# A gated recurrence with a ternary feed-forward block: float16 halves for input, gate weight and state weights, an unsplit first chunk, and loads issued a chunk sooner

## The chip, the cores and the metric

One core of a Trainium2 chip runs the whole program. The metric is the device time of one execution in microseconds (us), lower is better. Engines: PE (TensorE, matrix products into PSUM banks), DVE (VectorE), ACT (ScalarE), POOL (GpSimd), SP (SyncE, which here only issues transfers). Each engine works through its own list of instructions in order; semaphores join the lists.

## The reference

The input x has 32 sequences of 128 rows of 256 values; `ctx_1024` has the same shape. The first block is a recurrence over the 128 rows, the second is a feed-forward block with weights rounded to -1, 0 and 1.

```python
xh = layernorm(x)                                # q; k = v = ctx_1024
r_t     = decay * r_{t-1} + ctx_t * ctx_t
inp_t   = (xh_t * r_t) @ Wi.T + bi
gate_t  = sigmoid(inp_t @ Wg.T + bg)
blended = gate_t * state_{t-1} + (1 - gate_t) * inp_t
state_t = tanh(blended @ A.T + inp_t @ Bm.T)
out_t   = state_t @ Wo.T + bo
x1 = x  + tanh(g_xattn) * out
h  = relu(layernorm(x1) @ q(W1).T + b1)          # q(W) = clip(round(W / (mean|W| + eps)), -1, 1)
y  = x1 + tanh(g_ffn) * (h @ q(W2).T + b2)
```

## The kernel before, in words

The 128 rows of the sequences are cut into 16 chunks of 8 steps each; a chunk holds 8 steps of 32 sequences, that is 256 columns of activations, kept as two blocks (K = 2) of 128 partitions. Five chunks are in flight: while the recurrence of chunk c runs (`chain`), the input of chunk c+1 is projected (`project`), the rows of chunk c+2 are normalised (`norm`), the output product and residual of chunk c-1 are made (`attend`), the feed-forward block of chunk c-2 runs (`ffn`), and chunk c-3 is stored. Each engine has an order written out by hand: `first`, `second` and `third` for chunks 0, 1 and 2, then `body` for chunks 3 to 15, and after chunk 15 a written end. There is no planner; what an engine does between two steps of the recurrence is what stands between them in its `body`.

One step j of the recurrence goes round three engines. `gated_state` on DVE makes `mix` (L894), the float16 high part `m_hi` (L900), the same product in float32 `m_all` (L901) and the low part `m_lo` (L903). `step` on PE multiplies `m_hi` by both halves of A (L1340, eight products of 32 columns) and `m_lo` by the high half (L1346, four), on top of what `from_inp` had put into `pre_ps`. `tanh_step` on ACT (L585) makes the state, which DVE needs for step j+1. Everything else is placed between the steps.

Of the other work, these names matter. `inp_product` (L1309) on PE, in float32, then `inp_out` (L505) and `inp_high` (L511) on ACT and `inp_low` (L865) on DVE, which split the input into a high and a low part in float32r. `gate_high` and `gate_low` (L1282, L1291) and `from_inp` (L1260) on PE are 12 products each of float32r halves. `gate_out` (L526) on ACT. `normed_t` and `x1_t` on PE transpose the normalised rows. `output_product`, `hidden_product` and `y_product` (L1361, L1388, L1401) are float16 and bfloat16. `residual`, `x1_stats`, `x1_mean` on DVE give POOL's `rstd2_of` and `shift2_of` the statistics; ACT's `x1_apply` (L579) uses them, and PE's `x1_t` transposes what it made. `scan` (L851) on DVE is the running sum r. `add_bo`, `add_x1` and `add_b2` are transfers with addition that POOL issues. `store` and `load_norm` are transfers that SP issues.

The ternary weights are made once, in chunks 1 and 2, in 8 quarters: ACT's `side_sign` (L607) and DVE's `ternary` (L1050) for each. Chunk 0 is special: its state weights are split as Bm and A apart (`bm_hi`, `aw_hi`, `rest`), and its first step is made without `step`, by `from_rest` on the whole chunk. `keep_warm(n)` issues n products of zeros on PE. Its sums are unscaled; later chunks scale the input by a power of two (`unit_of`, L916 to L919) that comes from a running bound (`bound_of` on POOL, `bound_product` on PE, `bound_out` on ACT).

Of the kernel before, what the change touches and what calls it, by code (L numbers as in the profile page):

```python
# [4 lines left out]
def build(nc, x_in, x_rows_in, ctx_in, wsq_in, w1_in, w2_in, cols_in, rows_in, out):  # L5
    f32 = mybir.dt.float32
    f32r = mybir.dt.float32r
# [7 lines left out]
    P = 128  # L15
# [8 lines left out]
    STATE_SCALE = 2.0 ** 4  # L24
# [5 lines left out]
    MIXED_TOP = 2.0 ** 14  # L30
    NORMED_BOUND = 1.5 * D ** 0.5
# [8 lines left out]
    with ctx:  # L40
# [6 lines left out]
        wsq = [sb(f"wsq{n}", [P, K, D]) for n in range(5)]  # L47
        wg_hi, wg_lo = sb("wg_hi", [P, K, D], f32r), sb("wg_lo", [P, K, D], f32r)
        bm_hi, bm_lo = sb("bm_hi", [P, K, D], f32r), sb("bm_lo", [P, K, D], f32r)
        aw_hi, aw_lo = sb("aw_hi", [P, K, D], f32r), sb("aw_lo", [P, K, D], f32r)  # L50
        c_sum = sb("c_sum", [P, K, D])
        c_hi, c_lo = sb("c_hi", [P, K, D], f32r), sb("c_lo", [P, K, D], f32r)
# [14 lines left out]
        mx = sb("mx", [P, 3])  # L67
        mx_t = sb("mx_t", [3, 1])
        mx_d = sb("mx_d", [3, 3])
        top = sb("top", [P, 3])  # L70
        pow2 = sb("pow2", [P, 3])
        inv = sb("inv", [P, 3])
        sc = sb("sc", [P, 8])
        S_A, S_CH, I_CH, S_WO, S_X, S_H = (sc[:, n:n + 1] for n in range(6))
# [4 lines left out]
        thr = sb("thr", [P, 2])  # L79
        tops = sb("tops", [P, 3])  # L80
# [3 lines left out]
        i_a = sb("i_a", [P, 1])  # L84
# [3 lines left out]
        unit, inv_unit, tanh_unit = sb("unit", [P, 2]), sb("inv_unit", [P, 2]), sb("tanh_unit", [P, 2])  # L88
# [15 lines left out]
        inp_hi, inp_lo = sb("inp_hi", [P, K, N], f32r), sb("inp_lo", [P, K, N], f32r)  # L104
        rest = sb("rest", [P, K, N])
        rest_hi, rest_lo = sb("rest_hi", [P, K, N], f32r), sb("rest_lo", [P, K, N], f32r)
# [45 lines left out]
        bm_again, c_added = sem("bm_again"), sem("c_added")  # L152
        grown, parted, bounded = sem("grown"), sem("parted"), sem("bounded")
        bound_sum, bound_set = sem("bound_sum"), sem("bound_set")
        inv_unit_set, unit_set, scales_set = sem("inv_unit_set"), sem("unit_set"), sem("scales_set")
# [3 lines left out]
        rest_set, rest_hi_set, rest_lo_set = sem("rest_set"), sem("rest_hi_set"), sem("rest_lo_set")  # L159
# [28 lines left out]
        def fed(q, j):  # L188

            return upto(q, T, j + 1) - 1  # L190

# [20 lines left out]
        TERNARY_ORDER = (0, 2, 1, 3, 4, 5, 6, 7)  # L212
        CHUNK, NEXT_CHUNK, THIRD, FOURTH, FIFTH = ((0, n) for n in range(5))
        LAST, NEXT = (0, NC - 1), (0, NC - 2)
        PAR = (NC - 1) % 2
        END_ATT, END_T, END_Y = (ret_ps, att_ps), (inp_ps, pre_ps[1 - PAR]), (inp_ps, ret_ps)

# [11 lines left out]

        def step_cols(j):  # L230
            return slice(j * B, (j + 1) * B)

        QUARTERS = 4
        PREP = ["zero", "keep", "mx", "tops", "mx_t", "mx_d", "bound", "top", "inv", "s_ch", "bm_lo", "aw_lo",
                "a_lo", "c_lo", "gpart", "gmean", "thr", "gates_out", "wo_lo", "ternary0", "ternary2",
                "ternary3", "ternary1", "ternary5", "ternary4", "ternary6", "ternary7"]
        done = {name: n + 1 for n, name in enumerate(PREP)}
        APREP = ["gates", "wg", "bm", "aw", "a", "bo_b2", "bias_bound", "c", "sums", "wo", "side3", "side6",
                 "side0", "side2", "side4", "side5", "side1", "side7"]
        adone = {name: n + 1 for n, name in enumerate(APREP)}  # L240
        PPREP = ["wg_lo", "s_a", "sc"]
# [5 lines left out]
        def _(sp):  # L247
# [9 lines left out]
            for n in (WG, WA, BM):  # L257
                sp.dma_start(wsq[n][:, :, :], wsq_in[n]).then_inc(wsq_in_s[n], 16)
# [5 lines left out]
            sp.dma_start(c_sum[:, :, :], wsq_in[BM]).then_inc(bm_again, 16)  # L264
# [5 lines left out]
            def body(c):  # L270
                norm, project, chain, attend, ffn = stages(c)
                if norm:
                    load_norm(norm)
# [6 lines left out]
                if exists(plus(c, -3)):  # L280
                    store(plus(c, -3))
# [1413 lines left out]
```

## Time and profile before

| | |
|---|---|
| three runs | 309.85, 309.98, 311.41 us; median 309.98 |
| profiled execution, own time | 311.31 us |
| its span, first to last instruction | 309.5 us (1.8 us lie around it) |
| granted TensorE clock, mean | 0.994 of full speed |
| busy share | PE 95%, DVE 87%, ACT 81%, POOL 42% |
| first step of a chunk to the first of the next, chunks 4 to 13 | 16.75 us |

The span falls into a start (0 to 35 us, chunk 0), chunks 1 and 2 (to 70 us), twelve like chunks (to 271 us), chunk 15 (to 289 us) and an end (to 309.5 us). Busy shares are means over these, so the rows further down are taken from one chunk at a time.

### The profile page before, as it was taken

How to read it: one execution, taken by the hardware profiler on the slowest of the kernel's cores; microseconds unless marked ns; L12 is line 12 of the kernel's file. 1: busy time of each engine (PE TensorE's matmuls, PEld its weight loads, DVE VectorE, ACT ScalarE, POOL GpSimd, SP SyncE). 2: the span in 40 equal slices, each digit the busy share in tenths (PEclk: the TensorE clock that was granted, in tenths of full speed). 3: DMA queues.
4: the chain of work that ended last, by engine and by line, in shares of the span. 5: the costliest groups of instructions: out<-in, count | busy, mean ns of one | idle time of the engine just before them, and what ended most of it. 6: DMA issues, size and time to landing. Idle time of an engine off the chain costs nothing.

```text
span 309.5 us, 9519 instructions
## 1 busy us (share of the span) xinstructions
PE 295.2 (95%) x3595; PEld 261.2 (84%) x3595; DVE 267.9 (87%) x872; ACT 252.1 (81%) x604; POOL 128.6 (42%) x276
## 2 busy tenths in 40 slices
PE   6999899999999999999999999999999999986995
PEld 4777777897989899898989898989989898965784
DVE  5777999999999999999999999999999999686563
ACT  3677787978889898988888888899898887766593
POOL 3664025172634435262727263453526271613220
PEclk9999999999999999999999999999999999999899
DMA  7954214316264644546362626464464426271221
GB/s 261 390 159 111 68 37 105 67 19 123 101 105 137 102 140 70 169 72 167 54 151 64 123 100 104 136 103 140 71 172 71 103 40 129 43 133 21 51 36 68
DMA packets 21726, 33.39 MB, mean 108 GB/s; under 512 B 2096, under 2 KB 10544, under 8 KB 21552
## 3 DMA queue, kind: packets, MB, share of 16 engines
q0 software_dynamic: 10736, 12.06, 26.0%
q1 hardware_dynamic: 10512, 20.19, 19.1%
q8 instruction: 28, 0.46, 0.6%
q10 hardware_dynamic: 432, 0.53, 0.6%
q14 instruction: 18, 0.15, 0.1%
HBM read 16.52 MB, written 4.19 MB: 67 GB/s over the span
## 4 chain that ended last, share of the span: by engine, by line
PE 77%; DVE 13%; ACT 3%; issue 3%; POOL 2%; DMA 1%; DVEq 0%; POOLq 0%; ACTq 0%
PE y_ps L1401 16%; PE hid_ps L1388 15%; PE inp_ps L1309 9%; PE pre_ps L1340 7%; PE pre_ps L1260 6%; PE att_ps L1361 6%; PE pre_ps L1346 5%; PE ret_ps L1282 4%; PE ret_ps L1272 2%; PE ret_ps L1291 2%; PE att_ps L1370 2%; DVE w_q L1050 1%; DVE mix L894 1%; DVE m_hi L900 1%; DVE h_lo L956 1%
## 5 line engine op out<-in xcount | busy, mean ns | idle before, releaser
L585 ACT ACTIVATE state<-pre_ps,tanh_unit 128x64 f32<-128x64 f32 x120 | 37.0, 309 | 24.8 <-PE pre_ps L1346 24.4
L1401 PE MATMUL y_ps<-w_q,h_hi 128*128 128x256 bf16 x240 | 57.2, 275 | 0.0
L1401 PE MATMUL y_ps<-w_q,h_lo 128*128 128x256 bf16 x240 | 57.1, 275 | 0.0
L1388 PE MATMUL hid_ps<-xt_lo,w_q 128*128 128x256 f16 x240 | 55.5, 272 | 0.0
L1388 PE MATMUL hid_ps<-xt_hi,w_q 128*128 128x256 f16 x240 | 55.5, 272 | 0.0
L560 ACT ACTIVATE hid<-hid_ps,b_s 128x256 f32<-128x256 f32 x120 | 49.9, 471 | 0.6 <-PE hid_ps L1388 0.6
L1340 PE MATMUL pre_ps<-m_hi,a_hi 128*128 128x32 f16 x508 | 42.3, 178 | 5.3 <-DVE m_hi L900 4.4
L1340 PEld LDWEIGHTS pre_ps<-m_hi,a_hi 128*128 128x128 f16 x508 | 35.7, 96 | 11.1 <-DVE m_hi L900 7.2
L894 DVE SCALAR_TENSOR_TENSOR mix<-state,unit,inp 128x64 f32<-128x64 f32 x120 | 33.3, 278 | 9.8 <-ACT state L585 6.6
L1340 PE MATMUL pre_ps<-m_hi,a_lo 128*128 128x32 f16 x508 | 41.5, 176 | 0.0
L956 DVE TENSOR_TENSOR h_lo<-hid,h_hi 128x512 f16<-128x512 f32 x60 | 39.8, 683 | 0.6 <-ACT h_hi L566 0.4
L566 ACT CAST h_hi<-hid 128x512 f16<-128x512 f32 x60 | 36.8, 616 | 1.4
L366 POOL TENSOR_TENSOR ve<-mv,eps 128x2 f32<-128x2 f32 x15 | 3.3, 222 | 73.7 <-DVE mv L945 73.7
L1340 PEld LDWEIGHTS pre_ps<-m_hi,a_lo 128*128 128x128 f16 x508 | 31.8, 96 | 2.6
L1309 PE MATMUL inp_ps<-ret,wsq 128*128 128x256 f32 x128 | 33.9, 389 | 0.0
L1346 PE MATMUL pre_ps<-m_lo,a_hi 128*128 128x32 f16 x508 | 32.5, 177 | 0.4
L900 DVE TENSOR_TENSOR m_hi<-mix,gate 128x64 f16<-128x64 f32 x120 | 27.0, 225 | 5.2
L903 DVE TENSOR_TENSOR m_lo<-m_all,m_hi 128x64 f16<-128x64 f32 x120 | 27.3, 227 | 4.1
L1401 PEld LDWEIGHTS y_ps<-w_q,h_hi 128*128 128x128 f16 x240 | 23.4, 97 | 3.8
L1388 PEld LDWEIGHTS hid_ps<-xt_lo,w_q 128*128 128x128 bf16 x240 | 23.4, 97 | 3.7
L382 POOL DMA_DIRECT2D x_res<-bo_g x16 | 26.2, 1696 | 0.2 <-issue 0.2
L901 DVE TENSOR_TENSOR m_all<-mix,gate 128x64 f32<-128x64 f32 x120 | 26.1, 217 | 0.0
(219 smaller groups left out, 851.7 us busy)
## 6 DMA issues: line engine op xcount, KB each, us to landing
x_norm<-x_rows_in SPq DMA_DIRECT2D x16, 256.0 KB, 2.8
cx<-ctx_in SPq DMA_DIRECT2D x16, 256.0 KB, 3.2
x_res<-x_in SPq DMA_DIRECT2D x16, 256.0 KB, 3.5
x_res<-bo_g POOLq DMA_DIRECT2D x16, 256.0 KB, 5.0
x<-b_g POOLq DMA_DIRECT2D x15, 256.0 KB, 3.9
y_out<-y SPq DMA_DIRECT2D x15, 256.0 KB, 2.0
y<-x POOLq DMA_DIRECT2D x13, 256.0 KB, 3.3
w_raw<-w_in SPq DMA_DIRECT2D x2, 512.0 KB, 7.2
```

What stands on the lines that cost most here:

```text
L560: last = nc.scalar.activation(hid[:, p % 2, u, :], hid_ps[p % 2][:, u * N:(u + 1) * N], ACT.Relu, bias=b1_s[:, 2 * p + u:2 * p + u + 1], s ...
L566: nc.scalar.copy(h_hi[:, 2 * p:2 * p + 2, :], hid[:, p % 2, :, :]).then_inc(h_hi_set, 1)
L585: nc.scalar.activation(state[:, q[1] % 2, :, step_cols(j)], pre_ps[q[1] % 2][:, :].rearrange("p (k n) -> p k n", k=K)[:, :, step_cols(j)], ...
L894: nc.vector.scalar_tensor_tensor(out=mix[:, :, :], in0=before, scalar=unit[:, par:par + 1], in1=inp[:, par, :, step_cols(j)], op0=ALU.mult ...
L900: nc.vector.tensor_tensor(m_hi[:, :, :], mix[:, :, :], now, ALU.mult).then_inc(m_hi_set, 1)
L903: nc.vector.tensor_tensor(m_lo[:, :, :], m_all[:, :, :], m_hi[:, :, :], ALU.subtract).then_inc(m_lo_set, 1)
L956: nc.vector.tensor_tensor(h_lo[:, 2 * p:2 * p + 2, :], hid[:, p % 2, :, :], h_hi[:, 2 * p:2 * p + 2, :], ALU.subtract).then_inc(h_lo_set, 1)
L1309: last = nc.tensor.matmul(inp_ps[:, m * N:(m + 1) * N], wsq[WI][:, k, m * P:(m + 1) * P], ret[:, k, :], start=k == 0, stop=k == K - 1)
L1340: nc.tensor.matmul(pre_ps[q[1] % 2][:, m * N + j * B:m * N + (j + 1) * B], w[:, k, m * P:(m + 1) * P], m_hi[:, k, :], start=False, stop=Fa ...
L1346: last = nc.tensor.matmul(pre_ps[q[1] % 2][:, m * N + j * B:m * N + (j + 1) * B], a_hi[:, k, m * P:(m + 1) * P], m_lo[:, k, :], start=Fals ...
L1388: last = nc.tensor.matmul(hid_ps[p % 2][:, u * N:(u + 1) * N], w1_q[:, k, cut], v[:, par, k, :], start=n == 0, stop=n == len(terms) - 1)
L1401: last = nc.tensor.matmul(y_ps[:, t * D:(t + 1) * D], h[:, f, t * P:(t + 1) * P], w2_q[:, f, :], start=f == 0 and t == 0 and h is h_hi, st ...
```

## The change

- The input's two parts and the gate weight's and state weights' two parts become float16 instead of float32r. A + Bm is added on POOL from the two loaded weights (before: Bm is loaded a second time and A added by a transfer), scaled once in float32 (`c_whole`) and then split. The gate weight gets a power-of-two scale of its own, for which the largest values now fill a fourth column.
- Chunk 0 is handled as the others: it gets a unit (`bound_product(CHUNK)`, `unit_of(CHUNK)`, `scales_of(CHUNK)`), its step 0 is a `step`, and all its steps have `mix`. Its gate and its share from the input are products of whole float32 operands (`first_gate`, `first_from_inp`).
- The four quarters of the second ternary weight are made on ACT alone, by two instructions each (`whole`, `whole_sign`), not by `side_sign` and `ternary`.
- SP's `body` issues `x_res` first, then the rows and contexts of chunk c+3 (before: c+2), then the store.
- The written orders of PE, ACT, DVE and POOL change in all chunks. In `body` of PE both halves of a product now stand after one step, and `gate_high`, `gate_low`, `x1_t` and the input's products move.

```diff
-        wg_hi, wg_lo = sb("wg_hi", [P, K, D], f32r), sb("wg_lo", [P, K, D], f32r)
+        wg_hi, wg_lo = sb("wg_hi", [P, K, D], f16), sb("wg_lo", [P, K, D], f16)
-        c_hi, c_lo = sb("c_hi", [P, K, D], f32r), sb("c_lo", [P, K, D], f32r)
+        c_hi, c_lo = sb("c_hi", [P, K, D], f16), sb("c_lo", [P, K, D], f16)
-        inp_hi, inp_lo = sb("inp_hi", [P, K, N], f32r), sb("inp_lo", [P, K, N], f32r)
+        inp_hi, inp_lo = sb("inp_hi", [P, K, N], f16), sb("inp_lo", [P, K, N], f16)
...
         # SP body
-                if norm:
-                    load_norm(norm)
                 if chain:
                     sp.dma_start(x_res[:, c[1] % 2, :, :], x_in[number(chain)])
+                if exists(plus(c, 3)):
+                    load_norm(plus(c, 3))
                 if exists(plus(c, -3)):
                     store(plus(c, -3))
...
         # POOL body, after the change
+                if norm:
+                    rstd1_of(norm)
+                    bound_of(norm)
                 if project:
                     scales_of(project)
+                if chain and peeled != NC - 1:
+                    add_bo(chain)
                 if exists(plus(c, -3)):
                     add_x1(plus(c, -3))
                 if attend:
                     rstd2_of(attend)
                     shift2_of(attend)
+                    add_b2(attend)
                 if norm:
                     shift1_of(norm)
...
         # ACT, new
+            def whole(n):
+                nc.scalar.activation(round_of(n), quarter((w1_raw, w2_raw)[w], piece), ACT.Identity,
+                                     bias=whole_up[:, :], scale=per_mean[:, w:w + 1]).then_inc(rounded, 1)
+            def whole_sign(n):
+                nc.scalar.activation(quarter((w1_q, w2_q)[w], piece), round_of(n), ACT.Sign,
+                                     bias=whole_down[:, :]).then_inc(act_prep, 1)
...
         # PE, new
+            def first_gate(k):
+                for m in range(K):
+                    last = nc.tensor.matmul(FIRST_GATE[m][:, m * N:(m + 1) * N], wsq[WG][:, k, m * P:(m + 1) * P],
+                                            inp[:, 0, k, :], start=k == 0, stop=k == K - 1)
+            def first_from_inp(k):
+                for m in range(K):
+                    nc.tensor.matmul(pre_ps[0][:, m * N:(m + 1) * N], c_whole[:, k, m * P:(m + 1) * P], inp[:, 0, k, :],
+                                     start=k == 0 and m == 0, stop=False, skip_group_check=True)
```

The work that stands behind each step of `body`, before and after, by the names above (c-1 is `attend`, c-2 is `ffn`):

```
PE  before  (hidden 0) 0: hidden 1, normed_t, output 0 | 1: output 1, inp 0 | 2: inp 1, hidden 2
            3: y 0 1, hidden 3 | 4: y 2, from_inp 0 1, y 3 | 5: gate | 6: x1_t, y 4 5 6 | 7: y 7, bound
PE  after   0: hidden 0 1, normed_t | 1: output 0 1 | 2: inp 0 1 | 3: hidden 2 3
            4: y 0, gate | 5: x1_t, from_inp 0, y 1 2 | 6: y 3 4, from_inp 1 | 7: y 5 6 7, bound
ACT before  0: hidden 0, high 0 | 1: square, hidden 1 | 2: high 1, inp_out 0 1 | 3: inp_high, hidden 2, high 2
            4: carry, hidden 3, high 3, x1_apply | 5: norm_apply | 6: normed_high, gate_out | 7: state_high, y_out, bound_out
ACT after   0: hidden 0, high 0 | 1: hidden 1, y_out, high 1 | 2: inp_out 0 | 3: inp_out 1, inp_high, hidden 2
            4: x1_apply, high 2 | 5: hidden 3, high 3, gate_out | 6: normed_high, norm_apply | 7: carry, square, state_high, bound_out
DVE before  0: state_low, unit | 1: retain, low 0 | 2: residual, stats | 3: low 1 | 4: inp_low, mean, norm stats
            5: scan | 6: low 2 3 | 7: normed_low
DVE after   0: norm stats, state_low | 1: unit, norm mean, retain | 2: low 0, residual | 3: stats, mean
            4: low 1, inp_low | 5: scan | 6: low 2 3 | 7: normed_low
```

## Rows read from the trace of the kernel before

**Rows 1.** The page's chain that ended last, share of the span by engine

```profile
PE 77%; DVE 13%; ACT 3%; issue 3%; POOL 2%; DMA 1%; DVEq 0%; POOLq 0%; ACTq 0%
```

**Rows 2.** Busy time of each engine (us) in chunks 1, 6 and 15

```profile
35.40:52.30 16.90, 15.77 (x190) 13.02 (x191) 16.21 (x52) 13.25 (x31) 6.84 (x15) 1.00 0.15 38
...
120.09:136.85 16.76, 16.76 (x217) 15.24 (x215) 15.62 (x53) 14.87 (x37) 7.85 (x16) 1.00 0.49 113
...
270.70:290.00 19.30, 15.52 (x190) 12.28 (x189) 12.88 (x45) 11.20 (x27) 3.50 (x7) 0.91 0.40 69
```

**Rows 3.** The chain in order of time, chunk 14: start, duration (us), what

```profile
255.01 0.19 PE pre_ps L1340 x8
255.21 0.10 PE pre_ps L1346 x4
255.31 0.88 PE hid_ps L1388 x8
...
256.62 0.66 PE att_ps L1361 x6
...
264.14 1.43 PE pre_ps L1260 x12
...
266.32 1.05 PE ret_ps L1282 x8
267.37 0.48 PE ret_ps L1291 x4
```

**Rows 4.** Timeline of chunk 6, one step: PE, then DVE

```profile
123.09 0.18 PE L1340 MATMUL pre_ps<-m_hi,a_hi 128*128 128x32 f16 x1
...
123.93 0.28 DVE L894 SCALAR_TENSOR_TENSOR mix<-state,unit,inp 128x64 f32<-128x64 f32 x1
124.25 0.23 DVE L900 TENSOR_TENSOR m_hi<-mix,gate 128x64 f16<-128x64 f32 x1
...
124.65 0.23 DVE L903 TENSOR_TENSOR m_lo<-m_all,m_hi 128x64 f16<-128x64 f32 x1
```

**Rows 5.** Timeline of ACT in chunk 6

```profile
126.42 1.37 ACT L505 ACTIVATE inp<-inp_ps,bi_unit,unit 128x256 f32<-128x256 f32 x2 [0.20 <-PE inp_ps L1309]
127.66 0.31 ACT L585 ACTIVATE state<-pre_ps,tanh_unit 128x64 f32<-128x64 f32 x1
127.87 0.61 ACT L511 CAST inp_hi<-inp 128x512 fp32r<-128x512 f32 x1
128.38 0.84 ACT L560 ACTIVATE hid<-hid_ps,b_s 128x256 f32<-128x256 f32 x2
...
131.59 1.09 ACT L579 ACTIVATE xh<-x,shift,rs 128x256 f32<-128x256 f32 x2
```

**Rows 6.** Timeline of chunk 6: POOL's two powers, DVE's mix and scan

```profile
130.05 0.71 POOL L368 TENSOR_TENSOR rs<-ve,minus_half 128x2 f32<-128x2 f32 x1
...
131.46 1.75 POOL L303 TENSOR_TENSOR rs<-ve,minus_half 128x2 f32<-128x2 f32 x1
...
130.53 0.25 DVE L894 SCALAR_TENSOR_TENSOR mix<-state,unit,inp 128x64 f32<-128x64 f32 x1
...
131.38 1.34 DVE L851 TENSOR_TENSOR_SCAN r<-keep,cx 128x576 f32<-128x576 f32 x1
```

**Rows 7.** Timeline of the start: DVE, then ACT

```profile
13.45 0.18 DVE L1221 RECIPROCAL inv<-pow 128x3 f32<-128x3 f32 x1
...
19.92 0.31 ACT L585 ACTIVATE state<-pre_ps,sc 128x64 f32<-128x64 f32 x1 [0.68 <-PE pre_ps L1291]
```

**Rows 8.** Groups by line and form: busy us, mean ns of one

```profile
L1050 DVE SCALAR_TENSOR_TENSOR w_q<-w_raw,thr,side 128x512 bf16<-128x512 f32 x8 | 5.7, 738 | 0.0
...
L382 POOL DMA_DIRECT2D x_res<-bo_g x16 | 26.2, 1696 | 0.2 <-issue 0.2
```

**Rows 9.** Chunk 15: PE's longest wait, and the stretch after it

```profile
283.91 0.19 PE L1340 MATMUL pre_ps<-m_hi,a_hi 128*128 128x32 f16 x1 [2.21 <-DVE m_hi L900]
...
286.00:290.00 4.00, 4.00 (x37) 3.08 (x35) 1.43 (x4) 0.73 (x2) 0.00 (x0) 0.66 0.29 42
```

More of the change, by code:

```diff
@@ L431, in body @@
                     shift2_of(attend)
+                    add_b2(attend)
                 if norm:
-                    rstd1_of(norm)
                     shift1_of(norm)
-                if attend:
-                    add_b2(attend)
-                if chain and peeled != NC - 1:
-                    add_bo(chain)
             nc.gpsimd.memset(idle[:, :], 0.0).then_inc(idle_set, 1)
+            nc.gpsimd.memset(whole_up[:, :], WHOLE)
+            nc.gpsimd.memset(whole_down[:, :], -WHOLE)
             nc.gpsimd.memset(ident[:, :], 0.0).then_inc(const_set, 1)
@@ L754, in body @@
                     end_state_high(0)
-                if norm:
-                    carry(project)
+                if attend:
+                    x1_apply(attend)
+                if ffn:
+                    hidden_high(ffn, 2)
+                if chain:
+                    tanh_step(chain, 5)
                 if ffn:
@@ L905, in gated_state @@
[L905 to L909 removed]
+                if j == 0:
+                    dve.wait_ge(inp_set, upto(q, K))
@@ new lines, in gated_state @@
+                nc.vector.scalar_tensor_tensor(out=mix[:, :, :], in0=before, scalar=unit[:, par:par + 1],
+                                               in1=inp[:, par, :, step_cols(j)], op0=ALU.mult,
+                                               op1=ALU.subtract).then_inc(mix_set, 1)
+                if j == 0:
+                    dve.wait_ge(gate_set, upto(q))
+                dve.wait_ge(mix_set, upto(q, T, j + 1))
+                nc.vector.tensor_tensor(m_hi[:, :, :], mix[:, :, :], now, ALU.mult).then_inc(m_hi_set, 1)
@@ L1452, in first @@
             def first():
-                keep_warm(5)
                 pe.wait_ge(dve_prep, done["a_lo"])
+                step(CHUNK, 0)
+                keep_warm(7)
                 step(CHUNK, 1)
@@ L1481, in second @@
                 step(NEXT_CHUNK, 0)
-                keep_warm(7)
+                keep_warm(12)
+                step(NEXT_CHUNK, 1)
                 output_product(CHUNK, 0)
-                step(NEXT_CHUNK, 1)
                 output_product(CHUNK, 1)
@@ L1571, in body @@
                 if ffn:
-                    y_product(ffn, 2)
-                if project:
-                    from_inp(project, 0)
-                    from_inp(project, 1)
-                if ffn:
-                    y_product(ffn, 3)
-                if chain:
-                    step(chain, 5)
+                    y_product(ffn, 0)
                 if project:
@@ L1583, in body @@
                 if chain:
-                    step(chain, 6)
+                    step(chain, 5)
                 if attend:
                     x1_t(attend)
+                if project:
+                    from_inp(project, 0)
                 if ffn:
+                    y_product(ffn, 1)
+                    y_product(ffn, 2)
+                if chain:
+                    step(chain, 6)
+                if ffn:
+                    y_product(ffn, 3)
                     y_product(ffn, 4)
-                    y_product(ffn, 5)
-                    y_product(ffn, 6)
+                if project:
+                    from_inp(project, 1)
                 if peeled == NC - 1:
```

610 lines of the change are left out of this document (293 added, 317 removed).

## The prediction

> **What bounds the kernel now.** First the chain that ended last: 77% of the span is PE, 13% DVE [rows 1]. A share over stages says little, so next the busy time chunk by chunk. In chunk 6, which stands for chunks 4 to 13, PE is busy for all 16.76 us, DVE for 15.62, ACT for 14.87 [rows 2]. PE sets the pace, DVE is 1.1 us behind it, ACT 1.9. Chunk 1 is another case: DVE is busy for 16.21 of 16.90 us and PE holds products of zeros, so DVE sets it. In chunk 15 nothing is full: 19.30 us long, PE busy 15.52 [rows 2]; the steps wait for each other.
>
> Three prices carry the rest. **A product of 256 columns** in float16 or bfloat16: 8 in 0.88 us, 0.11 each; the float32r ones stand in 1.43 (12), 1.05 (8) and 0.48 (4) us [rows 3]. **One turn of the recurrence**: PE starts a step at 123.09, DVE's mix starts at 123.93, m_lo ends at 124.88 [rows 4]. PE takes m_lo about 0.19 after its step begins, when the eight products with m_hi are issued [rows 3], so the turn is 1.79 - 0.19 + about 0.03 for the signal, 1.63 us. A gap between two steps below that stalls PE. **ACT's pieces**, start to start: half of an input 0.62, tanh 0.21, a pass over 512 columns 0.51; a hidden pair takes 0.84, x1_apply 1.09 [rows 5].
>
> **The change part by part.** *float16 halves.* Per chunk 24 products leave 1.43 + 1.05 + 0.48 = 2.96 us and cost 24 x 0.11 = 2.64: 0.32 less [rows 3]. DVE's and ACT's splits keep their count and shapes, so they are costed at nothing; PE's pace covers them as long as DVE keeps below it. PE at 16.44 would still be above DVE's 15.62.
>
> *The new order in chunks 3 to 14.* I walk one chunk after the change. PE's pieces without waits come to about 16.2 (16.44 less some 0.2 that m_lo's lateness costs within steps now, an estimate from the walk of the chunk as it is). New tight places: output 0 and 1 make the gap after step 1: 0.29 + 2 x 0.66 = 1.61 [rows 3] against the turn of 1.63. After step 3 ACT has inp_out 1, inp_high and hidden 2 in a row, 0.62 + 0.51 + 0.84 behind a tanh that is itself 0.4 late for inp_out 0, so tanh 4 comes some 0.5 late; the gap there (0.29 + 1.76) leaves 0.4 spare. That costs 0.1. After step 6 DVE has two h_lo behind a gated_state that stands behind the scan of 1.34 [rows 6]: 0.17. Together about 0.3: 16.5, 0.25 less a chunk, and over 12 chunks **-3.0**. Bounds: 16.2 if no wait appears (-6.7), 16.75 if waits eat all (0); I take the middle, since each wait is small beside the spare time.
>
> *Ternary quarters.* Four DVE passes of 0.74 [rows 8] leave, 2.95 us; ACT exchanges four passes for eight. The quarters taken from DVE are 4 to 7, one of them (5) in chunk 1; chunk 1's list also hands quarter 3 to chunk 2. Chunk 1 is bound by DVE: 16.90 less two passes of 0.74 [rows 2, 8] is 15.4, and a late normalisation of chunk 3 (behind add_b2 on POOL) gives some back: **-1.3** (0 to -2). Chunk 2 gets seven of the new passes on ACT; its list is some 25 passes of 0.5 to 0.6, seven pairs or halves more and 8 tanh, 17.6 us, so ACT becomes the bound there: **+0.7** (0 to +1.8).
>
> *Start.* Before, tanh of step 0 is at 19.92, 6.5 us behind the reciprocal at 13.45 [rows 7]: between them stand two scalings, gate, rest and its split. After, behind the reciprocal come only c_whole, a_hi, a_lo, about 0.7 each, the gate and a step: some 3.5. But more stands ahead of it: norm_mean now waits behind the decay columns, and a reduction over two weights, one over the gate weight and unit_of go ahead, three to four passes that I put at 0.7 each, as the nearest DVE pass of that size [rows 8]; part of them fit before the reciprocal, so 1.6 later. So tanh of step 0 is 1.4 earlier. Each step of chunk 0 then carries a mix of 0.3 that it didn't have [rows 4]; keep_warm and half_sum cover about half: +0.5. **-0.9** (-2.5 to +1.5).
>
> *SP's order.* x_res, x_norm and cx of three chunks ahead are issued before the store. In chunk 6 no engine shows idle time for a load; the normalisation moves from after step 4 to after step 0 and takes back the lead. A load that came late would stop DVE at norm_stats, with the next gated_state behind it; its lead is a whole chunk, 16 us. 0.
>
> *Chunk 15 and the end.* PE waits there, 2.21 us at the longest, and in the stretch behind it (286 to 290) the granted clock is 0.66, so 2.7 of 4 us at 1.2 GHz, worth 1.4 us [rows 9]. In the new order two hidden products stand after steps 0 and 3 and x1_apply comes a step earlier: the walk gives gaps of 1.6 to 2.2 us, 13.9 from step 0 to step 7, against about 17 now. Two more y quarters (8 x 0.11) stand behind the last step, ahead of DVE's finish: +0.9. **-2.2** (-0.3 to -3.5, by whether the clock falls again: a wait of 1.7 remains after step 2, where no input product is left).
>
> **Sum.** -0.9 - 1.3 + 0.7 - 3.0 - 2.2 = -6.7. The profiled execution took 311.31 us (span 309.5 and 1.8 around it) and would take 304.6; it is the longest but one of all shown, so I carry the difference to the median, 309.98 - 6.7 = **303.3 us**.
>
> **The rivals.** *ACT and DVE take PE's gain.* If waits of the walk are 0.55 and not 0.3, the period stays at 16.75: -6.7 + 3.0, 306.3 us. For it: DVE at 15.62 with a turn of 1.63 in each of eight gaps. Against: the chunk before has the same load on both and no visible wait.
>
> *POOL in the way (slower).* rstd1_of moves from beside the scan to beside gated_state of step 2. POOL's power took 0.71 us alone and 1.75 when it began just behind the scan at 131.38 [rows 6]: they exclude each other. If the power goes first and holds DVE's mix, step 2, which has nothing spare, is late by up to 0.7, twelve times: +8.2, 311.5; and add_bo, 1.70 on POOL [rows 8], now stands ahead of rstd2_of, whose x1_apply must end before x1_t, one step earlier than before, with 0.1 to spare by my walk. It outweighs the gain from 0.55 a chunk on; with both, 313. Against: DVE's mix at 130.53 ran its 0.25 while the other power (130.05 to 130.76) was in work [rows 6]. The Trainium skill, SBUF — State Buffer, section Who interferes with whom, states the rule behind this: a DVE instruction with two SBUF inputs and a GpSimd instruction that reads SBUF share one pair of ports, and whichever was issued first holds the other up. The scan's row agrees; the mix's row does not. By the rule in every chunk the sum would be the 311.5 us above, by the mix's row the 303.3 of the forecast.
>
> *More than forecast.* No wait appears and the clock holds in chunk 15: -0.9 - 2 + 0.3 - 6.0 - 3, 298.4 us.
>
> *float16 costs what float32r costs.* 0.32 a chunk is gone; with the new order's waits, 307. The 0.11 of every other half-width product speaks against it; a chance of 0.03, kept with the first rival.
>
> **How the numbers follow.** Forecast (301 to 305.5) 0.54; more 0.08; period unchanged or no gain from float16 (305.5 to 308.4) 0.18; within 0.5% of 309.98 (308.4 to 311.5), which is about what can be told from no change, 0.08; slower 0.12. Faster is 0.54 + 0.08 + 0.18 = 0.80. The range leaves out the slower cases with half of the unchanged ones, and half of the best: 299.5 to 309.5.
>
> **What would show it.** The same windows on chunk 6: 16.4 to 16.6 us, PE near full, DVE above 15.4. A run of 12 products of from_inp at 1.32. PE's waits before L1340 in the chain: small, after steps 2, 4 and 6. POOL's power near 0.7. Chunk 2 with ACT above 16.5 busy; chunk 15 under 17 us with a clock above 0.95. I am wrong if DVE or ACT, not PE, heads the chain in chunks 3 to 14, or PE waits for x1_apply at the x1_t line, or the first step comes later than 20.7 us.

## The result, and the profile after

| | before | after |
|---|---|---|
| median of 20 runs each | 311.43 us (309.85 to 314.01) | 310.25 us (308.97 to 313.60) |
| ratio of the means, the slowest run after left out | | 0.9956, interval 0.9941 to 0.9972 |
| profiled execution, own time | 311.31 us | 311.00 us |
| its span | 309.5 us | 309.2 us |

The change makes the kernel about 0.4% faster, not 2%: the forecast of 303.3 us was wrong, and 310.25 lies outside its range. The run of 313.60 us, at a mean clock of 0.977, is the one that the ratio leaves out. With more runs the kernel before also has a higher median than the 309.98 us on which the forecast was put.

The stages, each from the start of DVE's m_lo of a step 0 to the next, in the two profiled executions (the first ends at step 1 of chunk 0, since the kernel before has no m_lo in step 0):

| stage | before, us | after, us | difference | forecast |
|---|---|---|---|---|
| start to step 1 of chunk 0 | 20.74 | 22.07 | +1.33 | -1.4 |
| chunk 0 from step 1 | 14.80 | 15.94 | +1.14 | +0.5 |
| chunk 1 | 17.69 | 17.94 | +0.25 | -1.3 |
| chunk 2 | 17.24 | 17.46 | +0.22 | +0.7 |
| chunks 3 to 14 | 200.94 | 199.64 | -1.30 | -3.0 |
| chunk 15 and the end | 38.09 | 36.15 | -1.94 | -2.2 |
| sum | 309.5 | 309.2 | -0.30 | -6.7 |

The chain that ended last, share of the span by engine, answers to [rows 1]; DVE has gone from 13% to 8%, ACT from 3% to 8%, and PE, at 76%, looks as much the bound as before, so the sign that the prediction named for being wrong, DVE or ACT at the head of the chain, did not show:

```profile
PE 76%; DVE 8%; ACT 8%; issue 4%; POOL 2%; DMA 1%; ACTq 0%; DVEq 0%; POOLq 0%
```

The same windows as in [rows 2], for chunks 1, 2, 6 and 15 of the kernel after (columns: stretch, length, busy us of PE, PE's weight loads, DVE, ACT, POOL, then clock, DMA share, GB/s):

```profile
38.00:55.90 17.90, 14.90 (x183) 11.43 (x183) 15.03 (x51) 12.04 (x28) 5.98 (x14) 1.00 0.30 68
55.90:73.40 17.50, 17.16 (x212) 14.34 (x213) 16.26 (x54) 17.46 (x44) 7.09 (x15) 1.00 0.38 75
123.30:140.00 16.70, 16.70 (x217) 14.97 (x217) 15.50 (x54) 14.72 (x38) 8.37 (x16) 1.00 0.52 113
...
273.00:292.00 19.00, 15.95 (x206) 13.16 (x205) 13.66 (x47) 12.75 (x32) 4.47 (x8) 1.00 0.26 58
```

Chunk 1 lost its DVE work, as foretold (16.21 busy to 15.03), and is no shorter. Chunk 2 is full of ACT, as foretold. Chunk 6 looks as before: PE busy for every microsecond of it. Chunk 15 has its clock back: 1.00 for 0.91 in [rows 2].

Three places of the trace after show where the gains went. **The start.** Windows of 2 us, then the chain in order of time:

```profile
6.00:8.00 2.00, 0.80 (x8) 0.47 (x5) 1.90 (x9) 0.21 (x2) 1.40 (x3) 1.00 1.04 372
8.00:10.00 2.00, 1.11 (x10) 1.08 (x11) 2.00 (x5) 0.16 (x1) 1.53 (x9) 1.00 1.00 328
10.00:12.00 2.00, 1.19 (x7) 0.77 (x5) 1.90 (x4) 1.97 (x6) 0.52 (x1) 0.92 1.07 424
12.00:14.00 2.00, 2.00 (x7) 1.55 (x6) 1.12 (x5) 0.64 (x2) 1.42 (x2) 0.50 1.06 446
```

```profile
10.63 0.70 DVE ret L886
...
11.47 1.84 PE inp_ps L1318 x4
13.31 1.71 PE hid_ps L1318 x4
...
16.88 0.19 DVE inv L1231
...
21.01 0.32 ACT state L596
```

PE is busy for half of the time from 6 to 12, then the clock falls to 1.2 GHz (0.50 in the window from 12 to 14), and the first input product takes 3.55 us; the same product takes 1.82 in a later chunk. The reciprocal comes at 16.88, before at 13.45 [rows 7]. The Trainium skill, TensorE: Matmul & The Clock Gate, section on HAM oscillation, says that a PE kept waiting for data falls back to half its clock; the trace of this execution agrees, with 0.50.

**The end of chunk 1.** POOL and ACT:

```profile
49.37 1.23 POOL L379 DMA_DIRECT2D x<-b_g  x1 [1.68 <-ACT xh L588]
50.18 1.26 POOL L313 TENSOR_TENSOR off<-mv,minus_one 128x2 f32<-128x2 f32 x1
51.52 0.20 POOL L316 TENSOR_TENSOR shift<-off,rs 128x2 f32<-128x2 f32 x1
...
51.75 1.09 ACT L549 ACTIVATE xh<-x_norm,shift,rs 128x256 f32<-128x256 f32 x2 [1.62 <-POOL shift L316]
52.75 0.29 ACT L596 ACTIVATE state<-pre_ps,pre_unit 128x64 f32<-128x64 f32 x1
```

ACT stands for 1.62 us at norm_apply of chunk 3, for a shift that POOL makes behind add_b2, which itself waits for ACT's x1_apply; the tanh of a step stands behind it in ACT's order.

**The middle.** The period is 16.645 us, 0.105 less than before. DVE's waits from 90 to 250 us, some 9.6 chunks (us in all, times, longest), before and then after:

```profile
DVE mix L894 <- ACT state L585: 1.4, 8, 0.2
```

```profile
DVE mix L909 <- ACT state L596: 1.7, 11, 0.2
```

DVE waits for 0.15 and 0.18 us a chunk. Most of the 1.1 us by which its busy time falls short of the period is no wait, so it is not simply room: it lies in short pauses, as between mix, m_hi, m_all and m_lo, eight times a chunk.

### The profile page after: what moved, and what is told of

Read it like the earlier page. It is cut to its first block, busy times and chain, and to the rows that moved or that the text cites. A ratio compares the mean times of both kernels' runs of the same rounds, so it can differ in the third digit from the quotient of the medians.

```text
span 309.2 us, 9499 instructions
## 1 busy us (share of the span) xinstructions
PE 292.0 (94%) x3569; PEld 252.0 (82%) x3569; DVE 265.3 (86%) x877; ACT 251.7 (81%) x608; POOL 135.7 (44%) x282
## 4 chain that ended last, share of the span: by engine, by line
PE 76%; DVE 8%; ACT 8%; issue 4%; POOL 2%; DMA 1%; ACTq 0%; DVEq 0%; POOLq 0%
PE y_ps L1419 17%; PE hid_ps L1406 14%; PE inp_ps L1318 8%; PE pre_ps L1358 7%; PE pre_ps L1364 6%; PE att_ps L1379 6%; PE pre_ps L1265 6%; PE ret_ps L1287 4%; PE att_ps L1388 2%; PE ret_ps L1277 2%; PE ret_ps L1296 2%; DMA cols<-cols_in 1%; PE hid_ps L1450 1%; ACT state L596 1%; DVE mix L909 1%
## 5 line engine op out<-in xcount | busy, mean ns | idle before, releaser
L1419 PE MATMUL y_ps<-w_q,h_hi 128*128 128x256 bf16 x240 | 55.6, 272 | 0.1
L1419 PE MATMUL y_ps<-w_q,h_lo 128*128 128x256 bf16 x240 | 55.6, 272 | 0.0
L596 ACT ACTIVATE state<-pre_ps,pre_unit 128x64 f32<-128x64 f32 x128 | 40.1, 314 | 11.9 <-PE pre_ps L1364 10.3
L909 DVE SCALAR_TENSOR_TENSOR mix<-state,unit,inp 128x64 f32<-128x64 f32 x128 | 35.7, 279 | 12.6 <-ACT state L596 8.5
L512 ACT ACTIVATE inp<-inp_ps,bi_unit,unit 128x256 f32<-128x256 f32 x31 | 24.1, 799 | 16.1 <-PE inp_ps L1318 16.0
L915 DVE TENSOR_TENSOR m_hi<-mix,gate 128x64 f16<-128x64 f32 x128 | 29.1, 227 | 5.5
L918 DVE TENSOR_TENSOR m_lo<-m_all,m_hi 128x64 f16<-128x64 f32 x128 | 29.0, 226 | 4.4
L1318 PE MATMUL inp_ps<-ret,wsq 128*128 128x256 f32 x124 | 31.9, 398 | 0.5 <-DVE ret L886 0.5
L379 POOL DMA_DIRECT2D x<-b_g x15 | 18.7, 1245 | 25.5 <-ACT xh L588 25.5
L916 DVE TENSOR_TENSOR m_all<-mix,gate 128x64 f32<-128x64 f32 x128 | 27.7, 217 | 0.0
```

The costliest lines, as they stand in the source:

```text
L596: nc.scalar.activation(state[:, q[1] % 2, :, step_cols(j)], pre_ps[q[1] % 2][:, :].rearrange("p (k n) -> p k n", k=K)[:, :, step_cols(j)], ...
L909: nc.vector.scalar_tensor_tensor(out=mix[:, :, :], in0=before, scalar=unit[:, par:par + 1], in1=inp[:, par, :, step_cols(j)], op0=ALU.mult ...
L915: nc.vector.tensor_tensor(m_hi[:, :, :], mix[:, :, :], now, ALU.mult).then_inc(m_hi_set, 1)
L918: nc.vector.tensor_tensor(m_lo[:, :, :], m_all[:, :, :], m_hi[:, :, :], ALU.subtract).then_inc(m_lo_set, 1)
L1318: last = nc.tensor.matmul(sums[:, m * N:(m + 1) * N], wsq[WI][:, k, m * P:(m + 1) * P], ret[:, k, :], start=k == 0, stop=k == K - 1)
L1419: last = nc.tensor.matmul(y_ps[:, t * D:(t + 1) * D], h[:, f, t * P:(t + 1) * P], w2_q[:, f, :], start=f == 0 and t == 0 and h is h_hi, st ...
```

## The experiments

Periods are from m_lo to m_lo in chunks 4 to 13 of each profile. Spans of single profiles differ by up to 2 us with the clock, so I compare stages. Each experiment is one profiled run, but for 8, 14 and 17 with six.

**1. The start, kept warm.**

```diff
-            keep_warm(34)
+            keep_warm(46)
             pe.wait_ge(const_set, 5)
             normed_t((0, 0))
-            keep_warm(7)
+            keep_warm(10)
             bound_product(CHUNK)
+            keep_warm(6)
```

> The changed kernel with more products of zeros at the start: 46 for 34 ahead of the first transposition, 10 for 7 behind it, 6 more ahead of the first input product. Theory (the clock fell because PE stood idle from about 7 to 11.5 us): the granted clock is 1.00 from 10 to 16 us, the two halves of the first input product take about 0.9 us each and not 1.84 and 1.71, the reciprocal of the weight maxima comes about 1.6 us before 16.88, the first tanh about 1.6 before 21.01, and the span falls by about 1.6 us. Rival (DVE's reductions, not the product, set the time of the reciprocal): the products are short but DVE's last maximum still ends at 13.1, and the first tanh moves by less than 0.5 us.

The chain of this run at the same place:

```profile
11.51 0.87 PE inp_ps L1318 x4
12.37 0.86 PE hid_ps L1318 x4
...
14.99 0.19 DVE inv L1231
...
19.12 0.32 ACT state L596
```

The products take 1.73 us, the reciprocal is 1.89 earlier, step 0 too (m_lo at 18.47 for 20.36). The span fell by only 1.2: in this run the clock fell in chunk 1, behind the stall there (0.91 from 38 to 56), and chunk 1 lasted 18.44 for 17.94.

What a fall at the start costs is shown; that the added products hold the clock there is not shown by this run alone. Of the fourteen profiles with the start as it was, seven have a clock of 0.79 from 10 to 18 us and step 0 at 19.90 to 20.36 (the kernel after, experiments 3, 7, 10, 11, 12, 15), and seven have 1.00 and step 0 at 18.24 to 18.57 (2, 4, 5, 6, 9, 13, 16). With the added products all four have 1.00 (1, 8, 14, 17; step 0 at 18.37 to 18.62).

**2. The shift ahead of add_b2 in chunk 1.**

```diff
+                shift1_of(FOURTH)
                 scales_of(THIRD)
                 rstd2_of(CHUNK)
                 shift2_of(CHUNK)
                 add_b2(CHUNK)
-                shift1_of(FOURTH)
```

> The changed kernel with one line moved in POOL's order for chunk 1: the shift of chunk 3's rows ahead of the statistics of x1 and the transfer add_b2, not behind them. Theory (ACT stood 1.6 us at norm_apply for this shift, and the last tanh of chunk 1 behind it): the gap of 3.81 us between the last two steps of chunk 1 falls to 2.2 to 2.4, chunk 1 lasts about 16.4 us and not 17.94, and the span falls by about 1.5 us. Rival (the time only moves: x1_apply, now later by POOL's three short passes, or chunk 2's full ACT takes it): chunk 1 and 2 together fall by less than 0.5 us.

ACT goes through without a pause:

```profile
47.09 1.00 ACT L540 ACTIVATE gate<-ret_ps,cols,pre_unit 128x256 f32<-128x256 f32 x2
47.99 1.09 ACT L549 ACTIVATE xh<-x_norm,shift,rs 128x256 f32<-128x256 f32 x2
48.97 0.30 ACT L596 ACTIVATE state<-pre_ps,pre_unit 128x64 f32<-128x64 f32 x1
```

The gap falls from 3.81 to 2.10, chunk 1 to 16.21, chunk 2 stays at 17.44: all 1.73 us of chunk 1 are gained. In this run the clock stayed at 1.00, with the start unchanged: step 0 at 18.30, the first step of chunk 1 at 35.97. So the fall at the start is a matter of the run.

**3. The old orders of the body with float16.** The four functions `body` of PE, ACT, DVE and POOL are those of the kernel before; their diff is the table of orders above, read backwards.

> The changed kernel with the body orders of PE, ACT, DVE and POOL for chunks 3 to 15 as they were before; float16 halves, the start, chunks 1 and 2 and SP's order stay changed. Theory (PE sets the pace in the old order and float16 takes 0.41 us of products from it; the new order hands most of that back to steps whose m_lo is late): the period in chunks 4 to 13 is 16.3 to 16.4 us, under the 16.645 of the new order, and these chunks gain about 3.5 us against the changed kernel. Rival (ACT and DVE take the gain in any order, since a turn of 1.63 us stands in each gap): 16.6 to 16.75. In chunk 15 the old order should give back most of its 1.9 us: from the first step of chunk 15 to the end 37.5 to 38 us and not 36.15.

A miss for the theory. In six of the ten chunks the period is 16.75 or 16.76, as before with float32r: in the old order too, float16 is worth nothing (which ring sets the period there was not followed). The other four are longer, 16.92 to 17.31; at three places there the residual waits for add_bo's transfer, which I take for the old POOL order behind the new SP order (not run apart).

```profile
DVE x L941 <- DMA x_res<-bo_g: 1.0, 3, 0.5
```

Chunk 15 and the end took 36.49 in the old order, at full clock to 308 us, where little of PE's work is left; that is 0.34 more than in the new order, not 1.9:

```profile
276.00:292.00 16.00, 12.20 (x175) 10.02 (x173) 11.81 (x41) 9.80 (x25) 3.45 (x6) 1.00 0.44 77
```

**4. float32r again, all else changed.**

```diff
-        wg_hi, wg_lo = sb("wg_hi", [P, K, D], f16), sb("wg_lo", [P, K, D], f16)
+        wg_hi, wg_lo = sb("wg_hi", [P, K, D], f32r), sb("wg_lo", [P, K, D], f32r)
...
```

The same for c_hi, c_lo, inp_hi and inp_lo.

> The changed kernel with the two parts of the input, of the gate weight and of the state weights as float32r again, everything else changed. Theory (PE is full, so a product's price goes into the period): the products of gate and from_inp take 3.03 us a chunk again and not 2.62, the period is 17.0 to 17.05 us for 16.645, and the span is about 5 us longer, 314. Rival (waits for m_lo, which float16 only uncovered, set the period): it stays below 16.8 and the span within 2 us of 309.2.

The rival was right: 16.64 to 16.66, span 308.4. In chunk 10 PE has 0.23 us more to do between the steps (y 0 and gate 1.87 for 1.76, the two stretches with from_inp 2.09 for 2.02 and 1.58 for 1.53). Its steps are shorter by nearly as much, eight of them 2.60 us for 2.79 with float16. The difference is how long PE waits for m_lo within a step. Two of the steps' second halves with float16, without such a wait and with it:

```profile
196.68 0.10 PE pre_ps L1364 x4
...
205.08 0.26 PE pre_ps L1364 x4
```

Eight steps without any wait take 8 x 0.29 = 2.32, so with float16 PE waits 0.47 us a chunk and its own list is 16.645 - 0.47 = 16.17 us long. The 0.41 of the expectation was too much: eight products of the gate took 1.05 us right behind a step in the kernel before [rows 3], and 0.94 here, where y 0 stands ahead of them.

**5. One more DVE pass.**

```diff
                 dve.wait_ge(x1_set, upto(q))
+                nc.vector.bn_stats(again[:, :], x1[:, q[1] % 3, 1, :])
                 for t in range(TILES):
```

> The changed kernel with one more DVE pass a chunk: the statistics of one tile of x1 (about 0.38 us) are taken a second time into a tile that nobody reads. Theory (DVE's list sets the period, since it waits only 0.16 us a chunk although its records leave 1.1 us between them): the gap between steps 3 and 4 grows from 1.98 to about 2.36 us and the period from 16.645 to 17.0. Rival (PE's products set it): the pass falls into DVE's idle time and the period stays within 0.1 of 16.645.

Between the two: the period is 16.765, 0.12 more for 0.38 of work. So DVE had 0.26 or more to spare, and its own list is at most 16.39 long. It is not the bound either.

**6 and 7. unit_of off DVE, with float16 and float32r.** ACT's bound_out writes inv_unit itself, which is then no power of two, and scales_of stands first in POOL's body.

```diff
             def unit_of(q):
                 par = q[1] % 2
+                if q[1] > 3:
+                    return
...
             def scales_of(q):
                 par = q[1] % 2
+                if q[1] > 3:
+                    pool.wait_ge(bound_set, upto(q))
+                    nc.gpsimd.tensor_tensor(unit[:, par:par + 1], inv_unit[:, par:par + 1], minus_one[:, 0:1],
+                                            ALU.pow).then_inc(unit_set, 1)
```

> The changed kernel with unit_of taken off DVE from chunk 4 on (its two short passes and their waits take 0.26 us, start to start): ACT writes the bound itself as inv_unit, POOL makes its reciprocal; the unit is then no power of two. Theory (DVE sets the period): the gap between steps 1 and 2 falls from 1.90 to about 1.64 and the period to about 16.4. Rival (PE's products, or the turn through ACT, set it): another gap grows by as much and the period stays above 16.55.

> The kernel of the run before with float32r halves again. Theory (DVE first, PE close behind it): with DVE relieved by 0.26 the products of float32r, 0.41 us a chunk more, are no longer covered: the period is about 16.55 to 16.6, some 0.15 to 0.2 above the float16 one. Rival (PE has slack in both): the period is the same as with float16.

16.635 and 16.645: nothing. The gap between steps 1 and 2 stayed at 1.89, so DVE did not set it. PE's list with float16 is 16.17 us without waits, DVE's at most 16.39, ACT is busy for 14.7, and still the period is 16.645: no engine's list is the bound. What is, has to be followed from engine to engine. In chunk 10 of the kernel after, ACT, then DVE, then PE (the chain, one period earlier than DVE's rows):

```profile
196.58 0.80 ACT L512 ACTIVATE inp<-inp_ps,bi_unit,unit 128x256 f32<-128x256 f32 x1 [1.20 <-PE inp_ps L1318]
197.18 0.28 ACT L596 ACTIVATE state<-pre_ps,pre_unit 128x64 f32<-128x64 f32 x1
197.35 0.80 ACT L512 ACTIVATE inp<-inp_ps,bi_unit,unit 128x256 f32<-128x256 f32 x1
198.18 0.62 ACT L518 CAST inp_hi<-inp 128x512 f16<-128x512 f32 x1
198.70 0.84 ACT L569 ACTIVATE hid<-hid_ps,b_s 128x256 f32<-128x256 f32 x2
...
204.50 1.09 ACT L549 ACTIVATE xh<-x_norm,shift,rs 128x256 f32<-128x256 f32 x2
205.48 0.32 ACT L596 ACTIVATE state<-pre_ps,pre_unit 128x64 f32<-128x64 f32 x1
```

```profile
205.83 0.28 DVE L909 SCALAR_TENSOR_TENSOR mix<-state,unit,inp 128x64 f32<-128x64 f32 x1 [0.16 <-ACT state L596]
...
206.61 0.23 DVE L918 TENSOR_TENSOR m_lo<-m_all,m_hi 128x64 f16<-128x64 f32 x1
```

```profile
190.34 0.17 PE pre_ps L1364 x4
190.51 1.76 PE hid_ps L1406 x16
192.27 0.44 PE ret_ps L1277 x4
...
193.00 1.32 PE att_ps L1379 x12
...
194.66 1.82 PE inp_ps L1318 x8
```

From inp_out 0 to the start of the tanh of step 7 ACT works with pauses of 0.1 at most, 8.90 us. DVE makes m_lo of the next step 0 from it, 1.41 until PE takes it. PE then has hidden, normed_t, output and the input's products, with steps 1 and 2 between them, 6.33 to the next inp_out 0 (PE's timeline has its m_lo at 190.25 and 206.90, the chain a tenth later). The three make 16.64: a ring, that is, a closed path on which each piece waits for the one ahead of it. gate and from_inp stand elsewhere on PE, unit_of elsewhere on DVE.

**8. Both small edits of 1 and 2.**

> The changed kernel with both small edits that were tried alone: more products of zeros at the start, and the shift of chunk 3's rows ahead of add_b2 in POOL's order for chunk 1. Theory (PE's idle stretch at the start and the stall at the end of chunk 1 are the two places after which the clock falls): the granted clock is 0.998 or more in every run, the gap before the last step of chunk 1 is 2.1, and the median is about 307.3 us, 4 under the kernel before. Rival (the clock falls at some other place in most runs whatever is done there): a median near 308.5 with clocks of 0.99.

307.32 us median (307.08 to 308.59), ratio 0.9869, interval 0.982 to 0.9917. The clock was 0.998 or more in four of six runs, not in all as the theory asked; it was 0.994 in the two of 307.94 and 308.59.

**9. norm_apply behind the tanh of step 7.**

```diff
-                if norm:
-                    norm_apply(norm)
                 if chain:
                     tanh_step(chain, 7)
+                if norm:
+                    norm_apply(norm)
```

> The changed kernel with one piece moved in ACT's body: norm_apply (0.98 us) behind the tanh of step 7, no longer ahead of it. Theory (no engine's list is the period; a ring through three engines is: ACT from inp_out 0 to tanh 7 without a pause, 8.9 us, then DVE's mix and m_lo of the next step 0, 1.3 us, then PE from the hidden products to the input's products, 6.4 us; neither the float16 products nor unit_of lie on it): the ring gets shorter until DVE's own list binds, which the run with one more DVE pass puts at 16.765 - 0.38 = 16.39; the period is 16.4 to 16.5. Rival (ACT's list as a whole or PE's sets it, which a move inside the list doesn't change): it stays at 16.64.

A miss: the period is 17.18. The piece left one ring and entered another; state_high now stands behind it, and DVE waits for it in each chunk, with the mix of step 1 behind:

```profile
DVE s_lo L931 <- ACT s_hi L555: 7.1, 10, 0.7
```

**10 and 11. The square moved too, with float16 and float32r.** Added to the edit of 9:

```diff
         # ACT
                 if norm:
                     carry(project)
-                    square(norm)
...
                     tanh_step(chain, 2)
+                if norm:
+                    square(norm)
         # POOL
-                if norm:
-                    rstd1_of(norm)
-                    bound_of(norm)
                 if project:
                     scales_of(project)
+                if norm:
+                    rstd1_of(norm)
...
                     add_x1(plus(c, -3))
+                if norm:
+                    bound_of(norm)
```

> The same, and the square of the contexts (0.6 us) moves from ahead of tanh 0 to the place behind tanh 2 where ACT waits 1.2 us for the input's product; POOL's scales_of and add_bo move ahead of bound_of, which needs the square. Theory: norm_apply no longer delays tanh 0, so the period is at DVE's bound, 16.4. Rival: bound_of, later by 5 us, or DVE's contact with POOL's power, holds a step, and the period is longer than that of the run before.

> The run before with float32r halves. Theory (with the ring open, PE's own list is next: 16.17 us with float16, 0.41 more with float32r): the period is 16.6, about 0.15 to 0.2 above the float16 one; so float16 is worth something only now. Rival (float16 halves are worth nothing in any order): the same period as with float16.

16.55 and 16.56: the wait for s_hi is gone, and 0.095 is gained, less than foretold. By the trace a second ring is only that much shorter; no run tests it by itself. It leaves ACT at the tanh of step 4, held up by inp_out 1, inp_high and hidden 2, goes through DVE without a pause from mix 5 to m_lo of step 0, and through the same stretch of PE. float32r costs 0.01 here.

**12 and 13. The same added work on PE, on the ring and off it.** For the open question I issued four transpositions twice: those of normed_t (behind step 0), then, with the same edit in x1_t, those behind step 5.

```diff
-                for t in range(TILES):
+                for t in tuple(range(TILES)) * (2 if 3 <= q[1] else 1):
```

> The changed kernel with the four transpositions of normed_t issued twice (from chunk 4 on): 0.44 us more on PE, behind step 0. Theory (a ring sets the period: ACT from inp_out 0 on, then DVE, then PE from step 0 to the input's products): these lie on the ring, and the period grows by all of it, 16.645 to 17.05 or more. Rival (PE's list as a whole, 16.17 without waits, has room for 0.44): it stays below 16.75.

> The changed kernel with the four transpositions of x1_t issued twice: 0.48 us more on PE, behind step 5. Theory (this place is off the ring: step 6 comes 0.5 us later, and ACT's tanh of step 6 stands behind gate_out until then anyway): the period stays below 16.75. Rival (any product on PE costs its time): it grows by the same as with the transpositions behind step 0.

PE's chain in the first and in the second:

```profile
193.77 1.76 PE hid_ps L1406 x16
195.52 0.87 PE ret_ps L1277 x8
```

```profile
200.39 0.93 PE att_ps L1388 x8
```

On the ring 0.43 more work cost 0.51 (17.155). Off it 0.44 more cost 0.24 (16.88): half, not nothing, and above the 16.75 of the expectation. By DVE's m_lo the gaps behind steps 1, 6 and 7 grew by 0.07 to 0.10 each. The order of the two is what the ring foretold, and neither PE's list as a whole nor DVE's can tell the places apart; why half of it came through off the ring is open.

**14. All edits that helped.** Those of 1, 2 and 10.

> The version with all edits that helped: products of zeros at the start, the shift ahead of add_b2 in chunk 1, norm_apply behind the tanh of step 7 and the square in ACT's wait for the input's product. By the profiles of the single edits: 307.32 us less eleven chunks of 0.095, 306.3 us; a range of 306 to 307.5 by whether the clock falls anywhere.

306.29 us median (305.93 to 307.95), ratio 0.9853, interval 0.9826 to 0.9879, as worked out. At full clock it takes 305.9 to 306.4.

**15. The steps of chunk 0.**

```diff
         # ACT
                 tanh_step(CHUNK, 5)
-                norm_apply(THIRD)
                 gate_out(NEXT_CHUNK)
...
                 tanh_step(CHUNK, 7)
+                norm_apply(THIRD)
         # PE
-                normed_t(THIRD)
-                bound_product(THIRD)
                 from_inp(NEXT_CHUNK, 1)
                 step(CHUNK, 7)
...
+                normed_t(THIRD)
+                bound_product(THIRD)
```

The waits that it aims at, ACT and PE of the kernel after:

```profile
31.87 1.09 ACT L549 ACTIVATE xh<-x_norm,shift,rs 128x256 f32<-128x256 f32 x2 [0.29 <-POOL shift L316]
32.87 1.00 ACT L540 ACTIVATE gate<-ret_ps,cols,pre_unit 128x256 f32<-128x256 f32 x2
```

```profile
34.02 0.63 PE L1277 MATMUL ret_ps<-ident,xh 128*128 128x128 f32 x4 [0.67 <-ACT gate L540]
```

> The changed kernel with three pieces of chunk 0 moved: ACT's norm_apply of chunk 2 behind the tanh of step 7 (before: behind step 5's, ahead of gate_out, where it waited 0.29 us for POOL's shift), and on PE normed_t and bound_product of chunk 2 behind step 7 and not ahead of it, where they waited 0.67 us for that gate. Theory (the steps of chunk 0 lost 1.1 us against the kernel before to this pair): tanh of step 6 comes 0.7 us earlier, the last two gaps of chunk 0 shrink from 2.48 + 3.19 to about 4.9 together, and the first step of chunk 1 is 0.7 us earlier. Rival (DVE's short passes behind gpart set the end of chunk 0 whatever stands ahead): less than 0.2 us.

The two gaps fall from 2.48 + 3.19 to 2.10 + 3.01, chunk 0 by 0.56; the first gap of chunk 1 takes 0.18 of it back. In this run the clock fell at the start and again between 36 and 72 (0.95), so that chunk 1 took 18.91.

**16. SP's order as before**, all else changed.

```diff
+                if norm:
+                    load_norm(norm)
                 if chain:
...
-                if exists(plus(c, 3)):
-                    load_norm(plus(c, 3))
...
-            load_norm(THIRD)
             run(body)
```

> The changed kernel with SP's order as before: rows and contexts of chunk c+2 first, then x_res, then the store. Theory (no load is on the path): the period stays at 16.645 to 0.05, no wait for a load of 0.2 us or more appears from chunk 3 on. Rival (the new place of norm_stats, behind step 0, needs the load that the new order issues a chunk sooner): DVE waits for x_norm behind step 0 of each chunk, and the period grows by 0.3 or more.

Neither: seven of the ten periods are 16.63 to 16.68, the others 18.02, 17.59 and 17.06, 2.7 us in all. The wait is ACT's, for the contexts at the square, which the new order has at the head of the body:

```profile
ACT cx L502 <- DMA cx<-ctx_in: 3.7, 4, 1.6
```

So the new body order rests on the loads a chunk sooner.

**17. Version 14 with the moves of 15.**

> The version of all edits that helped, with the three moves in chunk 0: 306.29 us less what chunk 0 gains by itself, about 305.6 us, if the clock does not fall where PE now has less to do in chunk 0.

307.2 us median (305.88 to 308.25), ratio 0.9856, interval 0.9807 to 0.9905. At full clock 305.88 and 306.00, no better than 14. In the profiles chunks 0 and 1 are 0.38 shorter together (33.48 for 33.86), and the start took 0.25 of it back (step 0 at 18.62 for 18.37). The clock fell in four of six runs, in 14 in two; six runs each are too few to tell whether the moves make it fall. Version 14 stays the best.

## Why the prediction was wrong

**The base.** I carried a difference from a profiled execution of 311.31 us to a median of 309.98, "the longest but one of all shown". By their times the three runs held two levels. In the runs of the kernel before beside experiments 8 and 14, those with a mean clock of 0.998 took 309.84 to 310.03 us and those with 0.992 to 0.994 took 311.05 to 311.76; the profile, with 0.994 and the fall in chunk 15 [rows 9], is of the second kind. The sum took the 1.4 us of that fall off a median that had none. A fair comparison is of runs at 0.998 or more: 309.84 to 310.03 before, 308.97 to 309.29 after, 0.7 us. The stages at full clock say the same: +0.43 up to chunk 1 (35.97 in experiment 2 for 35.54), +0.25, +0.22, -1.30, -0.34 (experiment 3), together -0.74.

**"PE sets the pace, DVE is 1.1 us behind it."** This is the step that failed for chunks 3 to 14. A busy time of 16.76 in 16.76 hid waits of PE within its steps (0.2 us before, 0.47 after), and 15.62 hid that DVE hardly waits. After the change the pace is a ring through ACT, DVE and PE (experiments 4 to 7 by what did nothing, 12 and 13 by what did). The term was -3.0 and measured -1.30: PE's own list, 16.2 by the forecast, is 16.17, but the period stayed at 16.645. The price of float16 was near, 0.32 forecast for 0.23 (experiment 4); its worth was nothing, because gate and from_inp are off the ring. ACT's run behind the late inp_out 0, which the forecast priced at 0.1, is on it. The first rival had this end, a period that stays; it stood at 0.18 with the case without a gain from float16, and its reason, DVE's and ACT's load, was half right.

**The start.** "So tanh of step 0 is 1.4 earlier": in the profile it is 1.1 later (21.01 for 19.92). 1.9 of the 2.5 is the clock (experiment 1: m_lo of step 0 at 18.47 for 20.36), which I watched in chunk 15 alone. The list of DVE ahead of the reciprocal was put right: 1.6 later forecast, 1.54 at full clock (14.99 in experiment 1 for 13.45). The rest lies behind the reciprocal, where "some 3.5" took 4.1, in both traces (16.88 to 21.01, 14.99 to 19.12); the reciprocal itself and POOL's scaling, 0.54 before c_whole starts (16.88 to 17.42), are not among the pieces named. The steps of chunk 0 cost 1.14 and not 0.5; a pair of waits made about half of it (experiment 15). At full clock the start and chunk 0 together cost 0.43, for a forecast gain of 0.9.

**Chunk 1.** "A late normalisation of chunk 3 (behind add_b2 on POOL) gives some back" named the place. It gave back all: 1.6 us at norm_apply, with the last tanh behind it, for a gain of 1.5 (experiment 2). The term was -1.3 and measured +0.25. The 16.90 that it starts from is the length of a window; from step 0 to step 0 chunk 1 took 17.69. **Chunk 2** became ACT's, as said, 17.46 busy of 17.50, for 0.2 and not 0.7.

**SP's order**, costed at nothing, is what the new body order rests on: with the old one the profile lost 2.7 us (experiment 16). I asked for the rows that the moved norm_stats needs, and not for the contexts that the moved square needs.

**Chunk 15.** -1.94 for -2.2. PE's product with m_lo in step 7, in the profiles before, after and with the old order:

```profile
288.66 0.25 PE L1346 MATMUL pre_ps<-m_lo,a_hi 128*128 128x32 f16 x4
```

```profile
287.11 0.27 PE L1364 MATMUL pre_ps<-m_lo,a_hi 128*128 128x32 f16 x4
```

```profile
291.70 0.25 PE L1364 MATMUL pre_ps<-m_lo,a_hi 128*128 128x32 f16 x4
```

The one in step 0 stood at 271.69, 273.33 and 276.30, so from step 0 to step 7 it took 16.97, 13.78 and 15.40 us, and from there to the end 20.84, 22.09 and 20.80. The walk was right: 13.9 for 17, and 0.9 more behind the last step, which measured 1.25. But the old order at full clock takes 36.49 for chunk 15 and the end, not 38.09 (experiment 3), so about 1.6 of the gain goes with the clock of the profile before, and 0.34 with the order, where the forecast had 1.4 and 0.8.

**POOL in the way.** This rival fell (its price, 12 x 0.7, is 8.4 and not 8.2). In chunk 10 the power ran beside mix and m_hi at their usual lengths, and in all 16 chunks it took 0.71 to 0.73; POOL, then DVE:

```profile
193.19 0.71 POOL L309 TENSOR_TENSOR rs<-ve,minus_half 128x2 f32<-128x2 f32 x1
```

```profile
193.38 0.28 DVE L909 SCALAR_TENSOR_TENSOR mix<-state,unit,inp 128x64 f32<-128x64 f32 x1
193.70 0.23 DVE L915 TENSOR_TENSOR m_hi<-mix,gate 128x64 f16<-128x64 f32 x1
```

By the rule of the Trainium skill, SBUF — State Buffer, section Who interferes with whom, the power, issued first, would have held mix up; the trace does not show it for a power on two columns.

## What to carry to other kernels

Where work goes round several engines, take none of them for the bound by its busy share: look for each engine's waits, and follow one period from wait to wait until it closes on itself. Work on that ring has its full price; work off it cost nothing (0.23 us of float32r, experiment 4) or half (0.44 us, experiment 13), and the next ring may be only a tenth of a microsecond shorter. Before an order moves, ask of each moved piece what it waits for at its new place, on POOL and SP too, and what stands behind it in its own engine's list. Before a difference is put on a median, see whether the runs hold two levels of the clock, and on which of them the profile lies.

## What the runs showed of the hardware

A fall of the clock to 1.2 GHz after a stretch in which PE had little to do cost 1 to 2 us: with it step 0 came at 19.90 to 20.36 us, without it at 18.24 to 18.57 (experiment 1). Whether and where it fell changed from run to run of one kernel: five of 20 runs of the changed kernel had a mean clock of 0.998 or more (308.97 to 309.29 us), eleven 0.993 or 0.994 (309.72 to 311.00). Of the seven profiles that began at full clock and still had the stall at the end of chunk 1, three fell behind it (experiments 1, 4, 6). With both places mended eight of twelve runs had 0.998 or more (experiments 8 and 14), for five of 20 without. A float16 product of 256 columns was 0.01 us shorter than a float32r one, 0.23 us for 24 (experiment 4).
